# The lists that set each engine's order of work, rewritten in all three stages of a fused attention and expert kernel

## What was changed

All lists of all four engines are written in another order. Functions, operations and transfers stay. Five waits are added in stage 2: two in `ksum_product` and one each in `x1_norm`, `den` and `qk_transpose`. The lists not shown (the other start lists, next and end of stage 2, and stage 3's lists of the other engines) are permuted in the same manner.

```diff
@@ -131,22 +131,22 @@
 
 
 PE_FIRST = """project_q:0:0 project_q:0:1 project_q:1:0 project_q:1:1 project_q:2:0 project_q:2:1 values_keys:0:0
-    values_keys:0:1 project_q:3:0 fold_weights:0 project_q:3:1 values_keys:1:0 values_keys:1:1 sim_norms
-    values_keys:2:0 fold_weights:1 values_keys:2:1 turn_features values_keys:3:0 values_keys:3:1 fold_weights:2
-    turn_kv den fold_gw:0 fold_gw:1 turn_scaled key_sums fold_g"""
-DVE_FIRST = """centre_wq split_near:0:0 wq_low split_near:0:1 stats_of:0:0 stats_of:0:1 split_near:1:0 moments:0 split_near:1:1
-    split_near:2:1 stats_of:1:0 stats_of:1:1 negatives:0:0 moments:1 negatives:0:1 features:0:0 stats_of:2:0
-    stats_of:2:1 features:0:1 moments:2 split_near:3:1 negatives:1:0 stats_of:3:0 sim_square negatives:1:1
-    stats_of:3:1 features:1:0 negatives:2:0 moments:3 features:1:1 negatives:2:1 features:2:0 sim_sum negatives:3:0
-    features:2:1 negatives:3:1 features:3:0 features:3:1 sim_split key_column masked_kv key_heads w2_low kvT_copy
-    den scaled_features gw_low:0 gw_low:1 f_low g_low"""
-ACT_FIRST = """split_high:0:0 wq_high split_high:0:1 split_high:1:0 split_high:1:1 split_high:2:0 split_high:2:1
-    scaled_queries:0:0 scaled_queries:0:1 exps:0:0 split_high:3:0 exps:0:1 scaled_queries:1:0 split_high:3:1
-    scaled_queries:1:1 exps:1:0 scaled_queries:2:0 exps:1:1 scaled_queries:2:1 base:0 exps:2:0 fold_copy:0 exps:2:1
-    scaled_queries:3:0 scaled_queries:3:1 exps:3:0 exps:3:1 fold_copy:1 high_weights:0 w2_high base:1
-    features_turned gate_exp fold_copy:2 gw_high:0 gw_high:1 f_high key_sums g_high"""
-POOL_FIRST = """order_tables row_scales:0 split_low:2 base_scales:0 row_scales:1 split_low:3 base_scales:1 row_scales:2 triangle
-    row_scales:3 sim_norm bias_sum base_scales:2 key_diagonal:0 base_scales:3 key_diagonal:1 sigmoid"""
+    values_keys:0:1 fold_weights:0 sim_norms project_q:3:0 project_q:3:1 values_keys:1:0 values_keys:1:1
+    turn_features fold_weights:1 values_keys:2:0 values_keys:2:1 values_keys:3:0 values_keys:3:1
+    fold_weights:2 turn_kv den fold_gw:0 fold_gw:1 turn_scaled key_sums fold_g"""
+DVE_FIRST = """centre_wq wq_low split_near:0:0 split_near:0:1 split_near:1:0 stats_of:0:0 stats_of:0:1 split_near:1:1
+    moments:0 split_near:2:1 stats_of:1:0 stats_of:1:1 moments:1 negatives:0:0 negatives:0:1 features:0:0
+    features:0:1 stats_of:2:0 stats_of:2:1 sim_square split_near:3:1 negatives:1:0 negatives:1:1 moments:2
+    stats_of:3:0 sim_sum features:1:0 features:1:1 stats_of:3:1 moments:3 negatives:2:0 negatives:2:1
+    features:2:0 negatives:3:0 features:2:1 negatives:3:1 features:3:0 features:3:1 w2_low key_column
+    masked_kv sim_split key_heads kvT_copy den scaled_features gw_low:0 gw_low:1 f_low g_low"""
+ACT_FIRST = """wq_high split_high:0:0 split_high:0:1 split_high:1:0 split_high:1:1 split_high:2:0 split_high:2:1
+    scaled_queries:0:0 scaled_queries:0:1 exps:0:0 exps:0:1 split_high:3:0 split_high:3:1 scaled_queries:1:0
+    scaled_queries:1:1 base:0 base:1 fold_copy:0 exps:1:0 exps:1:1 scaled_queries:2:0 scaled_queries:2:1
+    exps:2:0 exps:2:1 scaled_queries:3:0 scaled_queries:3:1 exps:3:0 exps:3:1 gate_exp w2_high fold_copy:1
+    features_turned high_weights:0 fold_copy:2 gw_high:0 gw_high:1 f_high key_sums g_high"""
+POOL_FIRST = """triangle row_scales:0 split_low:2 base_scales:0 row_scales:1 split_low:3 row_scales:2 base_scales:1
+    base_scales:2 row_scales:3 order_tables sim_norm sigmoid base_scales:3 bias_sum key_diagonal:0 key_diagonal:1"""
 
...
-DVE_START = """den+1:0 den+1:1 den+1:2 hidden_low:0 hidden_low:1 stats:0:0 stats:0:1 low_weights+1 aggr:0 centre_message:0
-    centre_message:1 f_low+1 stats:1:0 stats:1:1 den+2:0 aggr:1 centre:0 centre:1 hidden_low+1:0 den+2:1 add:0
-    den+2:2 add:1 stats:2:0 stats:2:1 stats+1:0:0 aggr:2 hidden_low+1:1 low_weights+2 normal_x1 stats+1:0:1
-    low_weights+3 aggr+1:0 h2_low f_low+2 stats+1:1:0 low_weights+4 stats+1:1:1 logits aggr+1:1 router:1 router:2
-    router:3 router:4 router:5 router:6 combine:2 den+3:0 den+3:1 hidden_low+2:0 den+3:2 combine:3 stats+2:0:0
-    centre+1:0 add+1:0 centre+1:1 stats+1:2:0 stats+2:0:1 hidden_low+2:1 add+1:1 aggr+2:0 stats+1:2:1 combine:4
-    low_weights+5 aggr+1:2 combine:5 combine:6 f_low+3 low_weights+6 combine:7 combine:8 combine:9 combine:10
-    stats+2:1:0 combine:11 stats+2:1:1 h2_low+1 combine:12 combine:13 aggr+2:1 centre+2:0 centre+2:1 logits+1
-    add+2:0 add+2:1 stats+2:2:0 stats+2:2:1 router+1:1 aggr+2:2 router+1:2 router+1:3 combine:14 router+1:4
-    router+1:5 combine:15 router+1:6"""
+DVE_START = """den+1:0 den+1:1 den+1:2 den+2:0 hidden_low:0 hidden_low:1 stats:0:0 stats:0:1 aggr:0 centre_message:0
+    centre_message:1 f_low+1 low_weights+1 stats:1:0 stats:1:1 den+2:1 aggr:1 centre:0 stats+1:0:0
+    stats+1:0:1 centre:1 add:0 add:1 den+2:2 stats:2:0 stats:2:1 hidden_low+1:0 aggr:2 hidden_low+1:1
+    normal_x1 low_weights+2 low_weights+3 h2_low low_weights+4 f_low+2 aggr+1:0 stats+1:1:0 stats+1:1:1
+    logits aggr+1:1 router:1 router:2 router:3 router:4 router:5 router:6 den+3:0 combine:2 den+3:1 den+3:2
+    stats+2:0:0 stats+2:0:1 low_weights+5 combine:3 combine:4 combine:5 centre+1:0 centre+1:1 aggr+2:0
+    hidden_low+2:0 hidden_low+2:1 add+1:0 add+1:1 stats+1:2:0 combine:6 stats+1:2:1 aggr+1:2 f_low+3
+    combine:7 combine:8 combine:9 combine:10 low_weights+6 combine:11 stats+2:1:0 h2_low+1 stats+2:1:1
+    combine:12 combine:13 aggr+2:1 centre+2:0 centre+2:1 combine:14 add+2:0 add+2:1 stats+2:2:0 stats+2:2:1
+    aggr+2:2 logits+1 router+1:1 router+1:2 router+1:3 router+1:4 combine:15 router+1:5 router+1:6"""
...
-PE_PLAN = """hidden+2:0 hidden+2:1 qk_transpose-1 expert:2 expert:3 expert:4 message+2 expert:5 h2_transpose+1 expert:6
-    mlp+2:0 expert:7 mlp+2:1 expert:8 expert:9 expert:10 expert:11 expert+1:0 expert:12 f_transpose+3 expert+1:1
-    expert:13 expert:14 expert:15"""
+PE_PLAN = """hidden+2:0 hidden+2:1 qk_transpose-1 expert:2 expert:3 message+2 mlp+2:0 mlp+2:1 h2_transpose+1
+    expert:4 expert:5 expert:6 expert:7 expert:8 expert:9 expert:10 expert:11 expert+1:0 expert:12
+    expert:13 expert+1:1 f_transpose+3 expert:14 expert:15"""
...
-DVE_PLAN = """qk_low-1 hidden_low+2:0 combine:2 hidden_low+2:1 stats+2:0:0 stats+2:0:1 combine:3 aggr+2:0 combine:4 combine:5
-    combine:6 h2_low+1 combine:7 den+3:0 den+3:1 stats+2:1:0 stats+2:1:1 combine:8 den+3:2 aggr+2:1 centre+2:0
-    combine:9 centre+2:1 combine:10 combine:11 add+2:0 add+2:1 stats+2:2:0 stats+2:2:1 combine:12 logits+1 aggr+2:2
-    combine:13 f_low+3 router+1:1 router+1:2 combine:14 router+1:3 router+1:4 combine:15 router+1:5 router+1:6"""
+DVE_PLAN = """hidden_low+2:0 qk_low-1 hidden_low+2:1 stats+2:0:0 stats+2:0:1 aggr+2:0 combine:2 stats+2:1:0 combine:3 combine:4
+    stats+2:1:1 combine:5 combine:6 den+3:0 aggr+2:1 combine:7 centre+2:0 den+3:1 h2_low+1 combine:8 den+3:2
+    combine:9 combine:10 combine:11 centre+2:1 add+2:0 add+2:1 stats+2:2:0 stats+2:2:1 aggr+2:2 combine:12 combine:13
+    logits+1 f_low+3 router+1:1 router+1:2 combine:14 router+1:3 router+1:4 router+1:5 router+1:6 combine:15"""
...
@@ -1018,11 +1018,11 @@
             def ksum_product(b):
 
                 if b == 1:
-
+                    pool.wait_ge(first["base_steps"].sem, first["base_steps"].at(NB - 1))
                     pool.wait_ge(first["ks_copied"], 1)
                     pool.wait_ge(first["f_lo"], 1)
-                if b != 2:
-                    pool.wait_ge(f_transposed.sem, f_transposed.at(b - 2))
+
+                pool.wait_ge(*((first["g_done"], 1) if b == 2 else (f_transposed.sem, f_transposed.at(b - 2))))
                 pool.tensor_tensor(key_product(b), feat[:, part(b), :], t["ksum"][:, :].unsqueeze(1).to_broadcast([P, N, C]),
                                    ALU.mult).then_inc(prod_ready.sem, 1)
 
@@ -1088,7 +1088,7 @@
 
             def x1_norm(b):
 
-
+                pool.wait_ge(logit_ready.sem, logit_ready.at(b - 1))
                 pool.wait_ge(lg_ready.sem, lg_ready.at(b - 1))
                 pool.tensor_scalar(nrm[:, 0, :], mv[:, 2, :, 1], float(C), None, ALU.mult).then_inc(rn_steps.sem, 1)
                 pool.wait_ge(rn_steps.sem, rn_steps.at(b, 1))
@@ -1265,7 +1265,6 @@
                         dve.tensor_scalar(nmax[:, slot:slot + 1], tmax[:, slot:slot + 1], -SCALE, None, ALU.mult).then_inc(nmax_ready.sem, 1)
 
             def den(b, step):
-
                 if step == 0:
                     dve.wait_ge(prod_ready.sem, prod_ready.at(b - 1))
                     dve.tensor_reduce(dens[:, 0, :].rearrange("p (t h) -> p t h", t=N), key_product(b).rearrange("p t (h k) -> p t h k", h=HEADS),
@@ -1275,6 +1274,7 @@
                     dve.tensor_scalar(dens[:, 1, :], dens[:, 0, :], ATTN_EPS, None, ALU.add).then_inc(z_steps.sem, 1)
                 if step == 2:
                     dve.wait_ge(z_steps.sem, z_steps.at(b - 1, 1))
+                    dve.wait_ge(fz_ready.sem, fz_ready.at(b - 2))
```

(117 more changed lines are left out.)

10 lines of the change are left out of this document (removed).

## What the kernel has to compute

```python
# layer 1: linear attention, x: 4 x 2048 x 256, 8 heads
q = (x @ Wq).reshape(B, L, H, d)
feat = jax.nn.elu(q) + 1.0
KV = jnp.einsum('nshd,nshv->nhdv', feat, q / L)
Ksum = feat.sum(axis=1)
Z = 1.0 / (jnp.einsum('nlhd,nhd->nlh', feat, Ksum) + ATTN_EPS)
msg = jnp.einsum('nlhd,nhdv,nlh->nlhv', feat, KV, Z) * L
msg = msg.reshape(B, L, D) @ Wm
x = x + _layernorm(msg, g1, b1)
mlp = jax.nn.relu(msg @ W1) @ W2
x = x + _layernorm(mlp, g2, b2)
# layer 2: 8 experts, causal attention with one head of 128
logits = xn @ sn - jax.nn.sigmoid(gates)          # unit rows, unit columns
mask = ...                                        # logits over 0, or the two best
q = jnp.einsum('tc,ecd,te->td', x, q_proj, m)     # k and v alike
attn = jax.nn.softmax(causal(q @ k.T / sqrt(D)), axis=-1)
final = jnp.einsum('td,edc,te->tc', attn @ v, o_proj, m * routing_weights)
```

## Where the time went without the edit

| | before |
| --- | --- |
| time, median of 3 runs | 301.82 us (301.51 to 302.03) |
| time of the profiled execution | 300.76 us |
| span of its slowest core | 299.2 us (cores 296.5 to 299.2) |
| granted TensorE clock, mean by core | 0.99 to 0.998 |
| TensorE matmul busy | 278.7 us (93%), 1906 matmuls |
| TensorE weight load busy | 261.3 us (87%), beside the matmuls |
| VectorE busy | 226.8 us (76%) |
| GpSimd busy | 168.3 us (56%) |
| ScalarE busy | 123.2 us (41%) |

### Profiler output for the unedited kernel

How to read it: one execution, slowest core, us unless ns; L and a number is a source line. 1 busy time by engine, 2 the same in 40 slices (tenths; PEclk the granted TensorE clock), 3 DMA queues, 4 the chain that set the end, 5 groups by cost and what they waited for, 6 DMA issues and landing times.

```text
span 299.2 us, 7207 instructions; the slowest of 8 cores (296.5 to 299.2 us)
## 1 busy us (share of the span) xinstructions
PE 278.7 (93%) x1906; PEld 261.3 (87%) x1906; DVE 226.8 (76%) x617; ACT 123.2 (41%) x282; POOL 168.3 (56%) x316
## 2 busy tenths in 40 slices
PE   8579999889799999999999999999999998999992
PEld 7479869788799999999999999999989876799871
DVE  0489678897987696887787787688897697767664
ACT  2267955247244216315314214204132576655441
POOL 3087796688787766748647647437112117532173
PEclk9979999999999999999999999999999999999998
DMA  5999612000000000000000000000000000010101
GB/s 150 293 336 283 209 41 110 2 0 2 2 3 1 0 2 1 3 0 2 1 2 2 3 0 2 1 2 1 3 0 0 4 0 2 0 36 2 36 30 43
DMA packets 5270, 12.06 MB, mean 40 GB/s; under 512 B 752, under 2 KB 2416, under 8 KB 5104
## 3 DMA queue, kind: packets, MB, share of 16 engines
q1 hardware_dynamic: 5232, 11.61, 12.5%
HBM read 10.56 MB, written 1.05 MB: 39 GB/s over the span
## 4 chain that ended last, share of the span: by engine, by line
PE 76%; issue 6%; POOL 5%; DVE 5%; DMA 3%; ACT 2%; SPq 1%; POOLq 0%; DVEq 0%; ACTq 0%
PE b_X L106 32%; PE b_F L106 17%; PE c_S L106 7%; PE a_qp L106 3%; DMA x<-x_in 3%; PE a_kvp L634 2%; PE c_Y L106 2%; PE c_T L1910 2%; POOL x L1786 2%; PE b_X L1533 2%; PE b_X L1535 1%; PE c_T L106 1%; PE b_X L1534 1%; POOL b_rstd L1056 1%; PE a_misc L670 1%
## 5 line engine op out<-in xcount | busy, mean ns | idle before, releaser
L106 PE MATMUL b_X<-w_lo,b_h2T_hi 128*128 128x384 f32 x224 | 71.0, 317 | 0.3 <-DVE b_acc L1419 0.2
L106 PE MATMUL b_X<-w_hi,b_h2T_hi 128*128 128x384 f32 x224 | 69.1, 309 | 0.0
L106 PE MATMUL b_X<-w_hi,b_h2T_lo 128*128 128x384 f32 x224 | 68.8, 307 | 0.0
L1419 DVE SCALAR_TENSOR_TENSOR b_acc<-b_X,b_mask,b_acc 128x384 f32<-128x384 f32 x112 | 59.0, 543 | 11.1 <-PE b_X L106 6.7
L106 PEld LDWEIGHTS b_X<-w_lo,b_h2T_hi 128*128 128x128 f32 x224 | 42.1, 188 | 2.1 <-issue 2.0
L106 PEld LDWEIGHTS b_X<-w_hi,b_h2T_hi 128*128 128x128 f32 x224 | 42.2, 188 | 0.1
L106 PEld LDWEIGHTS b_X<-w_hi,b_h2T_lo 128*128 128x128 f32 x224 | 42.1, 188 | 0.0
L1786 POOL TENSOR_TENSOR x<-x,c_term 128x256 f32<-128x256 f32 x24 | 17.7, 737 | 22.0 <-ACT c_term L1826 19.6
L1054 POOL TENSOR_SCALAR b_ve<-b_mv 128x2 f32<-128x2 f32 x24 | 6.0, 250 | 29.3 <-DVE b_mv L1303 28.6
L1056 POOL TENSOR_TENSOR b_rstd<-b_ve,minus_half 128x2 f32<-128x2 f32 x24 | 17.9, 747 | 3.6
L1196 ACT ACTIVATE b_u<-x,b_negmur,b_rstd 128x256 f32<-128x256 f32 x14 | 7.7, 595 | 26.5 <-POOL b_negmur L1087 26.5
(11 more groups left out here) (296 smaller groups left out, 866.6 us busy)
## 6 DMA issues: line engine op xcount, KB each, us to landing
x<-x_in SPq DMA_DIRECT2D x3, 512.0 KB, 12.0
raw_early<-Wkvq SPq DMA_DIRECT2D x4, 384.0 KB, 15.8
w_raw<-Wkvq SPq DMA_DIRECT2D x4, 384.0 KB, 12.2
w_raw<-xT_in SPq DMA_DIRECT2D x2, 512.0 KB, 11.1
wo_raw<-Wo SPq DMA_DIRECT2D x1, 1024.0 KB, 5.6
out<-x SPq DMA_DIRECT2D x4, 256.0 KB, 2.5
a_xT<-xT_in SPq DMA_DIRECT2D x2, 256.0 KB, 5.2
a_xT<-xT_in SPq DMA_DIRECT2D x1, 512.0 KB, 8.3
```

Source lines behind the costliest of these rows:

```text
L106: last = eng.matmul(out, a, b, start=(begin and i == 0), stop=(end and i == n - 1))
L1419: dve.scalar_tensor_tensor(out=acc[:, b % 2, i, 0:w], in0=expert_bank(k)[:, 0:w], scalar=mask[:, b % 2, i, e:e + 1], in1=acc[:, b % 2, i, ...
```

## Timing with the edit

The edit cost 1.1% of the run time.

The changed kernel took 304.77 us (304.2 to 305.55, 4 runs) where the kernel before took 301.66 us beside it: a ratio of 1.0106, 95% interval 1.0072 to 1.0140, so 3.1 us slower. On another chip, later, it took 302.1 us against 300.3 us: 1.0078 (1.0051 to 1.0105). The profiled execution took 304.2 us. Executions in which some cores of a die ran at a mean clock near 0.9 (10 to 16 us longer, whichever the kernel) are left out of all times and ratios.

What follows compares the result with a forecast made beforehand. TensorE was taken to bound the kernel almost throughout, leaving only latency chains and the tail to change. The sum was 301.8 + 0.7 + 0.2 + 0.4 - 0.6 = 302.5 us, range 299.6 to 305.2.

Steps and rivals of the forecast that it cites:

- 0.50 for slower: Whole kernel: the chance given to a time more than 0.2% slower than before; faster by over 0.2% had 0.37.
- the sum's two largest terms, +0.7 and -0.6 us: Stage 1: TensorE waits for similarity norms and key sums, 0.7 us lost; kernel's end: GpSimd's closing additions start 0.6 us earlier.
- Stage 3's transposes too soon behind the last score: Stage 3: second half's first transposes stand five output products behind the last score, where there were nine; 0.4 us added.
- Stage 1's similarity norms in TensorE's way: Stage 1: TensorE waits 0.3 us for the similarity matrix's square, and block 1's key sums some 0.4 us more; 0.7 us added.
- The added waits: Stage 2: the new waits are for things long done, so they cost 0 us.
- Steady blocks: Stage 2's steady blocks: next feature transpose stands two expert products ahead of use, formerly three and a gate product; 0.2 us added.
- start of stage 2: Start of stage 2: effect could not be settled; counted as 0 us, with 1.5 us either way.
- The tail 0.6 us sooner: Kernel's end: two output products, not four, behind the last value product let GpSimd's closing six additions start some 0.6 us earlier.

## Afterwards

### Why the prediction was right in its direction and wrong in its parts

The forecast was 302.5 us, 0.7 us slower, with 0.50 for slower; measured were 304.77 us on the first chip and 302.1 us on the second, 3.1 and 1.8 us slower. Direction and range held. That is in part luck: the sum's two largest terms, +0.7 and -0.6 us, were both wrong and nearly cancelled, and what was left pointed the right way with a quarter to two fifths of the size.

The main cause of the slowdown is the new order of the first half of stage 3. With stage 3's new lists alone the kernel took 1.0067 times the time before, and with the first half of stage 3 put back in the changed kernel the ratio went from 1.0078 to 1.0014. The new TensorE list does all value products of that half before seven of the eleven scores, where three of the seven stood among them before, and VectorE's list has additions of 1.07 us ahead of the last maximum. With stage 3's new lists alone the last score began 1.1 us later, its maximum 1.9 us later and the last exponentials 1.0 us later. TensorE then stands still for 2.4 us, where it stood for 1.3. On some cores (4 of 8 in each of two profiled executions of the changed kernel) its clock is at half for 3.4 us there. That the late scores and maxima are what counts in that half is read from these times; no run changed them and nothing else.

- **Stage 3's transposes too soon behind the last score, +0.4 us.** The place and the resource, the softmax, were right, the size was not, and the second half was left out. Where the clock held, stage 3 took 56.0 us with the new lists alone and 55.5 us with its first half put back, against 55.1 us before: about 0.5 us for the first half and 0.4 us for the second. Where the clock fell it took 57.6 us. And it was not the distance behind the last score alone. With the last four scores put early the wait was still 2.2 us, at another instruction.
- **The clock was left out.** No term of the sum had it. The fall costs about 1.6 us on a core (57.6 less 56.0 us for stage 3), more than the wait itself grew. The time is that of the slowest of 8 cores, so a fall on some of them is enough to be paid in full.
- **Stage 1's similarity norms in TensorE's way, +0.7 us.** Wrong in sign: stage 1's new lists alone made the kernel faster, 0.9966 (0.9940 to 0.9991), about 1.0 us. The forecast had TensorE wait 0.3 us for the square of the similarity matrix, by a time for the features (24.9 us) that no row gives, and 0.4 us more at block 1's key sums. With the new lists TensorE waited for the square on no core, and at the key sums on one core, for 0.4 us, where the kernel before waited 0.2 to 0.4 us on three. I followed one stretch of the stage, from 25 us on, and did not look at the products ahead of it. There the 25th matmul of the queries' products began 0.6 us sooner in the median of the 8 cores. Beside that, only 2 cores lost the clock in the second block's products, against 5 before, which may be chance.
- **The added waits, 0 us.** The waits themselves hold nothing up: stage 2's body took 196.5 us with them and without. But they are 25 more instructions, and with them an instruction fetch lands in the last store. That store was waited for 2.1 to 2.3 us before and 2.5 to 3.4 us after, about 0.6 us at the end of the kernel. That the fetch delays the store is argued from its place in time, from the few late packets of the store, and from eight profiles, five with it and three without; no run moved the fetch by itself.
- **Steady blocks, +0.2 us; start of stage 2, 0 us.** Stage 2 with the new lists alone took 196.5 us, as before. The changed kernel has small gaps in the middle (19.77 of 20 us busy on one core), but the stage as a whole is no longer.
- **The tail 0.6 us sooner.** It failed: with the old first half and the new second half of stage 3, the stage took 55.5 us, not 54.5. Fewer products behind the last value product did not bring GpSimd's closing additions forward: the last six began 3.5 us ahead of TensorE's last matmul with the old lists and with the new ones.

What stays open is the difference between the two chips, 1.0106 and 1.0078: the intervals overlap. In the first profile all four cores of one die were at a clock of 0.81 for 17.7 us in stage 1, and there they ended stage 1, at the scaled features, at 40.9 to 44.0 us. The slowest core was one of them, and 2.4 of the 3.4 us between its span and that of the slowest core before were lost in stage 1, so in that execution this clock cost more than stage 3 did. No other profile has it. In the three unprofiled executions on that chip the lowest mean clock of a core was 0.970 to 0.979, in the four on the second chip 0.985 or 0.986, so it was probably not that one execution alone; but I can't say whether the change draws it.

### What to carry to other kernels

Where a chain of scores, maximum and exponentials ends in a wait of the bounding engine, look at when each link of the chain comes and at what the other engines do ahead of it, not only at how much filler stands behind the last link. A gap's price is more than its length where the clock falls behind it, and with eight cores one falling core is enough. A change of order is to be priced stage by stage, since here a gain of 0.34% in stage 1 was hidden under a loss of 0.67% in stage 3; and waits that "cost nothing" still lengthen the program.
